# One unrolled stage for the second layer's projections, choice of experts and routing, in place of a looped stage and a stage behind it

## The chip, the cores and the metric

The kernel runs on one core of one Trainium2 chip. The metric is the device time of one execution in microseconds; lower is better. Engines are named PE (TensorE, matrix multiplies), DVE (VectorE), ACT (ScalarE), POOL (GpSimd) and SP (SyncE, which only issues DMA transfers here).

## The reference, cut to what matters

Two layers work on x of shape (8, 512, 128), so on 4096 tokens of 128 features. The change is in the second layer alone:

```
xn = layernorm(x)
# attention, 16 heads of 8
Q = rope(xn @ W_q.T); K = rope(xn @ W_k.T); V = xn @ W_v.T
s = softmax(causal(Q K.T / sqrt(8))) V @ W_o.T
# mixture of 64 experts, 4 per token
sel = sigmoid(xn @ expert_sel.T)            # (4096, 64)
sel_val, sel_idx = top_k(sel, 4)
out = sum over the 4 chosen e of sel_val * relu(xn @ keys[e]) @ values[e]
x = x + s * silu(out)
```

## The kernel before

The first layer (input projections, a recurrence of 512 steps, its own small mixture of 8 experts, an output projection) fills the first two thirds of the time and is not touched. The second layer runs these functions one after the other, each a block of its own that all engines enter and leave together:

- `phase_norm` leaves the normalised tokens in `s.xc`, 128 tokens on the partitions, in `NT` = 32 tiles. A batch b is `TQ` = 4 tiles.
- `phase_qkv` goes over the 8 batches in loops of two. For each batch DVE copies four tiles into `xs`, PE transposes them into `psT`, ACT copies them to `xT`, and PE multiplies: `psL` (scores of the 64 experts), `psP` (query and key, each plain and with swapped features) and `psV` (values). ACT takes exp of the scores into `sel` (L1465). DVE's `rotate` makes query and key (`qk`, L1355 to L1357, m = 0 for query and 1 for key). ACT and POOL split each into three bf16 parts, `parts` (ACT L1470 and L1475, POOL's `lower` L1497 and L1500), and SP writes the parts to the tensor `qk6` in HBM with seven transfers per batch (L1330, 1.5 MB), waits until they landed (L1333) and frees the slot. After each pair of batches DVE's `choose` finds the four best experts by four rounds of maximum, first place that has it, one-hot mask (`s.one`) and removal (L1368 to L1387).
- `phase_route1` turns the choice into rows of a table of slots (96 tiles of 128 rows, each tile for one expert, tokens in order of expert). Masks are added to `picks`, PE counts with a triangle and with ones, DVE runs a chain over the 32 tiles (L2146), finds where each expert starts by doubling (L2155, L2156), and gets the four `s.place` numbers of each token with four passes over 128x2048 elements (L2171 to L2173). ACT multiplies the tokens by their four weights at the same time (`gate`, L2188, 128 instructions).
- `phase_second` is attention with the experts in its middle. At its start SP loads `qk6`, and POOL scatters the weighted tokens with 128 indirect transfers to `rows1` by `s.place` (L1988). Later it gathers the results from `rows1o` by the same numbers (L2020).
- `phase_last` projects and stores.

Nothing reorders instructions: each engine runs its own queue as written, and waits on semaphores (`step(...)` of `Tally` issues an instruction and waits for it, `step.mark` issues it alone, `alternate` waits for the one ahead of it).

## Time and profile before

| | us |
|---|---|
| device time, median of 3 runs (lowest, highest) | 1972.76 (1968.92, 1981.47) |
| device time of the profiled execution | 1975.17 |
| its span from the first to the last instruction | 1973.6 |
| busy in the span: PE, DVE, ACT, POOL | 1293.2, 1236.8, 816.4, 948.1 |

The span is what the rows below lie in, with times counted from its start; the profiled execution's own time is 1.57 us more. A busy share over the whole span says little here, since the functions follow each other and each has another engine that it waits for. So the time has to be read by stretches: the second layer's projections and choice of experts lie from about 1224.6 to 1374, its routing from 1374 to 1422, and the rest of the second layer behind that.

### The profile page before, as it was taken

What the parts mean: (1) busy time and instruction counts of PE and PEld (TensorE: products, weight loads), DVE (VectorE), ACT (ScalarE), POOL (GpSimd) and SP (SyncE); (2) the same over time, 40 slices, a digit from 0 to 9 for tenths busy, and PEclk for the clock granted to TensorE, in tenths of its full rate; (3) what the DMA queues carried; (4) which work ended last, traced back from release to release, by engine and by line L of the source; (5) the groups of instructions that cost most, each with busy time, mean ns of one, the idle gap of its engine ahead of it and who ended that gap; (6) DMA issues with size and microseconds to landing.
All of it is one profiled execution on the core that took longest, in us unless ns stands there. A gap on an engine that the chain in (4) does not pass through costs nothing. (4 is left out here: it accounts for less than half of the span.)

```text
span 1973.6 us, 72897 instructions
## 1 busy us (share of the span) xinstructions
PE 1293.2 (66%) x26633; PEld 930.5 (47%) x26634; DVE 1236.8 (63%) x2404; ACT 816.4 (41%) x1278; POOL 948.1 (48%) x1122
## 2 busy tenths in 40 slices
PE   4600004499999999999995242541088877776887
PEld 2300003378888888888884232330033346662334
DVE  5586545356666666666665895788767741125885
ACT  3553431234444444444443111222636643334666
POOL 3438874345545555455551341221177734446773
PEclk9855556799999999999998555775569989998999
DMA  2044444735555565555554331232144579995562
GB/s 63 23 139 140 123 131 114 203 80 106 98 94 101 94 107 97 93 100 98 98 101 130 122 107 35 75 114 69 39 122 140 136 194 290 293 293 143 122 134 71
DMA packets 240123, 238.42 MB, mean 121 GB/s; under 512 B 29311, under 2 KB 210109, under 8 KB 240057
## 3 DMA queue, kind: packets, MB, share of 16 engines
q1 hardware_dynamic: 204425, 171.52, 36.2%
q0 software_dynamic: 21808, 53.48, 11.1%
q10 hardware_dynamic: 13824, 12.59, 2.1%
q8 instruction: 35, 0.57, 0.1%
q14 instruction: 31, 0.25, 0.0%
HBM read 146.90 MB, written 93.62 MB: 122 GB/s over the span
## 5 line engine op out<-in xcount | busy, mean ns | idle before, releaser
L838 DVE TENSOR_TENSOR c_aq<-c_q,c_a 128x256 f32<-128x256 f32 x1024 | 432.3, 425 | 243.0 <-PE c_q L776 215.6
L852 ACT ACTIVATE c_a<-c_args,c_half_ln 128x1024 f32<-128x1024 f32 x258 | 287.7, 1115 | 365.2 <-PE c_args L728 365.2
L776 PE MATMUL c_q<-c_aq,c_rot 64*64 64x128 f32 x8192 | 423.5, 272 | 0.8 <-issue 0.8
L789 PE MATMUL c_ys<-c_aq,c_cy 64*64 64x256 f32 x4096 | 315.5, 378 | 2.0 <-issue 2.0
L764 PE MATMUL c_q<-s_mv,s_st 64*64 64x128 bf16 x4104 | 258.0, 222 | 6.3 <-issue 1.5
L1928 ACT ACTIVATE a_pt<-a_psB 128x512 f32<-128x512 f32 (+1 forms) x352 | 184.8, 557 | 157.1 <-PE a_psB L1683 149.7
L1836 DVE TENSOR_REDUCE a_top<-a_psA 128x1 f32<-128x512 f32 (+3 forms) x352 | 211.9, 638 | 59.1 <-PE a_psA L1683 55.7
L776 PEld LDWEIGHTS c_q<-c_aq,c_rot 64*64 64x64 f32 x8192 | 228.4, 134 | 34.2 <-issue 0.6
L1663 PE MATMUL a_psA<-a_key,a_q 48*64 48x512 bf16 (+3 forms) x1024 | 152.1, 325 | 99.3 <-DMA a_key<-qk 44.3
L721 PE MATMUL c_args<-s_alog,c_sel 64*64 64x512 bf16 x1032 | 209.3, 383 | 8.9 <-DMA s_marg<-lnp 5.9
L728 PE MATMUL c_args<-s_marg,c_sel 56*64 56x256 bf16 x2064 | 205.8, 275 | 0.0
L879 POOL TENSOR_TENSOR c_rot<-c_eye_j,s_cos_c 128x512 f32<-128x512 f32 x64 | 67.0, 1047 | 255.3 <-PE c_ys L789 253.1
L764 PEld LDWEIGHTS c_q<-s_mv,s_st 64*64 64x64 bf16 x4104 | 151.1, 105 | 74.2 <-issue 28.3
L1663 PEld LDWEIGHTS a_psA<-a_key,a_q 48*64 48x64 bf16 x1024 | 67.2, 109 | 202.4 <-issue 193.8
L1087 PE MATMUL e_psX<-s_ident,e_x 80*128 80x80 f32 x16 | 3.3, 294 | 232.6 <-DMA e_wo<-wo 232.6
L1676 PE MATMUL a_psB<-a_q,a_key 49*64 49x512 bf16 (+3 forms) x1024 | 146.6, 322 | 1.9 <-ACT a_pt L1928 1.0
L789 PEld LDWEIGHTS c_ys<-c_aq,c_cy 64*64 64x64 f32 x4096 | 141.0, 133 | 6.6 <-issue 3.0
L2020 POOL DMA_INDIRECT s_xc<-rows1o,s_place x128 | 121.3, 947 | 46.4 <-issue 38.7
L1881 DVE TENSOR_SCALAR s_wide<-a_psB 128x512 f32<-128x512 f32 x48 | 33.2, 692 | 140.2 <-PE a_psB L1768 140.2
L1683 PE MATMUL a_psA<-a_mask,a_eye 64*64 64x128 bf16 x1024 | 113.3, 228 | 0.0
L1087 PEld LDWEIGHTS e_psX<-s_ident,e_x 80*128 80x128 f32 x16 | 2.1, 168 | 234.7 <-DMA e_wo<-wo 234.7
L1988 POOL DMA_INDIRECT rows<-s_wide,s_place x96 | 94.0, 980 | 32.5 <-issue 32.5
(304 smaller groups left out, 2889.9 us busy)
## 6 DMA issues: line engine op xcount, KB each, us to landing
hdp<-t_hparts SPq DMA_DIRECT2D x96, 128.0 KB
s_st<-st SPq DMA_DIRECT2D x128, 96.0 KB
s_mv<-hdp SPq DMA_DIRECT2D x128, 96.0 KB
s_mv<-hdp SPq DMA_DIRECT2D x256, 48.0 KB
rows<-s_zeros SPq DMA_DIRECT2D x32, 384.0 KB
a_q<-qk SPq DMA_DIRECT2D x64, 192.0 KB
a_key<-qk SPq DMA_DIRECT2D x64, 192.0 KB
s_wide<-rows POOLq DMA_DIRECT2D x48, 256.0 KB, 5.5
```

The source lines that it names most:

```text
L721: nc.tensor.matmul(args[64 * y:64 * y + 64, bank, :], sel[0:64, 0, 64 * y:64 * y + 64], flat(s.alog[:, :, :]), start=first, stop=not first ...
L728: ins = nc.tensor.matmul(args[64 * y:64 * y + 64, bank, c * DI:(c + 1) * DI], sel[64:120, 2 * bank + c, 64 * y:64 * y + 64], s.marg[64:120 ...
L764: ins = nc.tensor.matmul(q[64 * o:64 * o + 64, half, x, 0:P], st[64 * x:64 * x + 64, slot, u, pair, :], mv[64 * x:64 * x + 64, slot, u, o, ...
L776: ins = nc.tensor.matmul(q[64 * y:64 * y + 64, half, x, 0:P], rot[64 * x:64 * x + 64, slot, v, :], aq[64 * x:64 * x + 64, j % 4, y, cols], ...
L789: ins = nc.tensor.matmul(ys[64 * y:64 * y + 64, x, 0:DI], cy[64 * x:64 * x + 64, slot, y, 64 * v:64 * v + 64], aq[64 * x:64 * x + 64, j % ...
L838: nc.vector.tensor_tensor(aq[:, j % 4, :, cols], q[:, half, :, 0:P], a[:, j % RING_A, :, cols], ALU.mult).then_inc(aq_ready, 1)
L852: ins = nc.scalar.activation(a[:, at:at + 2, :, :].rearrange("p u y e -> p u (y e)"), args[:, :, :], ACT.Tanh, bias=half_ln2[:, 0:1], scal ...
L1663: ins = nc.tensor.matmul(psA[at:at + MQ, bank, lo:lo + w], q[0:KR, slot, h0 + j, qt * P + at:qt * P + at + MQ], key[0:KR, slot, h0 + j, 0: ...
L1676: ins = nc.tensor.matmul(psB[at:at + MQ, bank, lo:lo + w], key[UP:UP + KR + 1, slot, h0 + j, kt * P + at:kt * P + at + MQ], q[UP:UP + KR + ...
L1836: v.tensor_reduce(top[:, slot % 2, h0:h0 + hn, qt], psA[:, (slot * NG + g) % 2, 0:hn * w].rearrange("p (h w) -> p h w", w=w), AX.X, ALU.ma ...
L1928: nc.scalar.activation(pt[:, hg % 2, h0:h0 + hn, ROWS[kt]:ROWS[kt + 1]], psB[:, (hg * NG + g) % 2, 0:hn * w].rearrange("p (h w) -> p h w", ...
L2020: nc.gpsimd.indirect_dma_start(out=got[:, t % GOT, c, :], out_offset=None, in_=d["rows1o"], in_offset=bass.IndirectOffsetOnAxis(ap=s.place ...
```

## The change

`phase_qkv` and `phase_route1` become one function, `phase_choose`, written out without loops. All eight batches are first transposed (straight from `s.xc`, without the copies to `xs`) and scored, and DVE chooses at once: an instruction that gives the eight largest of 64 in order (`v.max`) and one that gives their places (`v.max_index`) per tile, 32 of each. The reciprocal is taken of the winners alone. The one-hot masks are made in bf16 for all tiles together, one scan over 2048 elements counts along the tiles of a partition (`runs`), and three groups of four matrix multiplies add up, in `psR`, the counts of the partitions ahead, the scan, and the start of the expert. DVE masks the sums and takes the top eight of each tile (32 more `v.max`), which are the places in order of expert, and sorts them back to the order of the choice with a rank. ACT's weighting of the tokens stands behind its eight exp in the queue and ahead of the splitting into parts. The rotations of batch 0 stand around the routing in DVE's queue, those of batches 1 to 7 behind it. SP does not wait for the transfers of `qk6` any more; ACT does, ahead of each reuse of a slot of `parts`. The slots of one expert are now filled partition by partition, where they were filled tile by tile.

```diff
-def phase_qkv(nc, d, s):
+def phase_choose(nc, d, s):
...
+        psT = k.ps("psT", [P, 2, 512])
+        psL = k.ps("psL", [P, 2, 512])
+        psR = k.ps("psR", [P, 4, 512])
...
+        gate_order = []
+        for t in range(NT + 1):
+            gate_order += [(t, c) for c in range(1, K1) if t < NT] + ([(t - 1, 0)] if t else [])
...
         @block.sync
+            sp.dma_start(sel_w[:, :], d["sel_w"]).then_inc(sel_in, 16)
+            sp.dma_start(number_f[:, :], d["number1"]).then_inc(table_in, 16)
+            sp.dma_start(tri_f[:, :], d["tri"]).then_inc(table_in, 16)
...
+            sp.dma_start(tile_no[:, :], d["tile_no"]).then_inc(loaded, 16)
+            for b in range(B):
+                sp.wait_ge(low, b * 2 + 2)
+                for m, i, at in ((0, 0, slice(0, 4, 3)), (0, 0, slice(5, 6)), (0, 1, slice(1, 5, 3)), (0, 2, slice(2, 3)),
+                                 (1, 0, slice(0, 3)), (1, 1, slice(3, 5)), (1, 2, slice(5, 6))):
+                    dst = d["qk6"][m, b:b + 1, at].rearrange("a c k h t -> (a k h) c t")
...
...
...
+                    sp.wait_ge(named, 1)
+                    sp.dma_start(d["expert_of"].rearrange("(p a) -> p a", p=P), expert_i[:, :]).then_inc(written, 16)
+                if b == 5:
+                    sp.wait_ge(written, 16)
+                    sp.dma_start(s.tile_expert[:, :], d["expert_of"].rearrange("(o t) -> o t", o=1)).then_inc(written, 16)
+            sp.wait_ge(written, 32)
+            for r in range(2):
+                sp.wait_ge(out[r], B // 2 * 112)
...
         @block.vector
+            def rotate(b, m):
+                r, ps = b % 2, (psT, psL)[m]
...
+                dve.wait_ge(projected, b * 2 + m + 1)
...
+                step.mark(v.tensor_tensor(qk[:, r, m, :], ps[:, 0, :], cos[:, :], ALU.mult))
+                step(v.tensor_tensor(prod[:, m, :], ps[:, 1, :], sin[:, :], ALU.mult))
+                v.tensor_tensor(qk[:, r, m, :], qk[:, r, m, :], prod[:, m, :], ALU.add).then_inc(qk_ready, 1)
+            for b in range(B):
+                dve.wait_ge(raised, b + 1)
+                step(v.tensor_scalar(sel[:, rows(b), :], sel[:, rows(b), :], -1.0, -1.0, ALU.mult, ALU.add))
+                for t in range(b * TQ, (b + 1) * TQ):
+                    v.max(most[:, t, :], sel[:, t, :]).then_inc(best, 1)
+                for t in range(b * TQ, (b + 1) * TQ):
+                    dve.wait_ge(best, t + 1)
+                    step.mark(v.max_index(idx8[:, t, :], most[:, t, :], sel[:, t, :]))
+                step(v.tensor_scalar(least[:, rows(b), :], most[:, rows(b), 0:K1], -1.0, None, ALU.mult))
+                v.reciprocal(s.chosen[:, rows(b), :], least[:, rows(b), :]).then_inc(chose, 1)
+            step.settle()
+            step(v.tensor_copy(idx[:, :, :], idx8[:, :, 0:K1].rearrange("p t c -> p c t")))
...
+            same = lambda out, c: v.tensor_tensor(out, number[:, :, :], idx[:, c:c + 1, :].to_broadcast([P, E1, NT]), ALU.is_equal)
+            step.mark(same(picks[:, :, :], 0))
+            step.mark(same(hot[:, 0], 1))
+            step(same(hot[:, 1], 2))
+            step.mark(v.tensor_tensor(picks[:, :, :], picks[:, :, :], hot[:, 0], ALU.add))
+            step.settle()
+            step.mark(same(hot[:, 0], 3))
+            step(v.tensor_tensor(picks[:, :, :], picks[:, :, :], hot[:, 1], ALU.add))
+            v.tensor_tensor(picks[:, :, :], picks[:, :, :], hot[:, 0], ALU.add).then_inc(picked, 1)
...
+            v.tensor_tensor_scan(flat(runs[:, :, :]), flat(fresh[:, :, :]), flat(picks[:, :, :]), 0.0, ALU.mult, ALU.add).then_inc(ran, 1)
...
+            rotate(0, 0)
+            dve.wait_ge(totalled, 1)
+            step(v.tensor_scalar(tiles[:, :], psT[:, 0, 0:E1], 1.0 / P, (P / 2 - 0.5) / P, ALU.mult, ALU.add))
+            step(v.tensor_scalar(tiles[:, :], tiles[:, :], ROUND, -ROUND, ALU.add, ALU.add))
+            step(v.tensor_tensor_scan(end[:, :], one_f[:, :], tiles[:, :], 0.0, ALU.mult, ALU.add))
+            v.tensor_tensor(start[:, :], end[:, :], tiles[:, :], ALU.subtract).then_inc(based, 1)
...
+            dve.wait_ge(ranked, 1)
+            for n in range(4):
+                es = slice(n * EB, (n + 1) * EB)
+                v.tensor_tensor(masked[:, es, :], psR[:, n, :].rearrange("p (e t) -> p e t", t=NT), picks[:, es, :], ALU.mult).then_inc(masked_all, 1)
+            dve.wait_ge(masked_all, 4)
+            for t in range(NT):
+                step.mark(v.max(slots8[:, t, :], masked[:, :, t]))
+            step.settle()
+            step(v.tensor_tensor(of_rank[:, :, :, :], is_rank[:, :, :, :], slots8[:, :, 0:K1].rearrange("p t k -> p k t").unsqueeze(1).to_broadcast(wide), ALU.mult))
+            step(v.tensor_reduce(place_f[:, :, :], of_rank[:, :, :, :].rearrange("p c k t -> p c t k"), AX.X, ALU.add))
+            step(v.tensor_scalar(place_f[:, :, :], place_f[:, :, :], -1.0, None, ALU.add))
+            v.tensor_copy(s.place[:, :, :], place_f[:, :, :].rearrange("p c t -> p t c")).then_inc(placed, 1)
...
+            v.tensor_copy(expert_i[:, :], expert[:, :]).then_inc(named, 1)
+            rotate(0, 1)
+            for b in range(1, B):
                 for m in range(2):
...
+                    rotate(b, m)
...
         @block.tensor
+            def project(b, m):
+                if b >= 1:
+                    pe.wait_ge(qk_ready, b * 2 - 1 + m)
+                for n in range(2):
+                    ins = nc.tensor.matmul((psT, psL)[m][:, n, :], w[:, 2 * m + n, :], xT[:, b, :], start=True, stop=True)
+                ins.then_inc(projected, 1)
...
+            turn(0)
+            turn(1)
+            pe.wait_ge(sel_in, 16)
+            for b in range(B):
+                score(b)
+                if b + 2 < B:
+                    turn(b + 2)
+            pe.wait_ge(loaded, 64)
+            pe.wait_ge(raised, B)
+            for m in range(2):
+                project(0, m)
+            def sums(lhs, rhs, first, last):
+                for n in range(4):
+                    ins = nc.tensor.matmul(psR[:, n, :], lhs[:, :], rhs(n), start=first, stop=last, skip_group_check=True)
+                return ins
+            es = lambda n: slice(n * EB, (n + 1) * EB)
+            pe.wait_ge(picked, 1)
+            pe.wait_ge(prepared, 5)
+            sums(before, lambda n: flat(picks[:, es(n), :]), True, False)
+            pe.wait_ge(ran, 1)
+            pe.wait_ge(qk_ready, 1)
+            nc.tensor.matmul(psT[:, 0, 0:E1], ones[:, :], runs[:, :, NT - 1], start=True, stop=True).then_inc(totalled, 1)
+            sums(ones, lambda n: flat(runs[:, es(n), :]), False, False)
+            pe.wait_ge(based, 1)
+            sums(ones, lambda n: start[:, es(n)].unsqueeze(2).to_broadcast([P, EB, NT]), False, True).then_inc(ranked, 1)
+            project(1, 0)
+            pe.wait_ge(masked_all, 4)
+            project_v(0)
+            for b in range(1, B):
+                if b > 1:
+                    project(b, 0)
+                project(b, 1)
+                project_v(b)
...
         @block.scalar
         def _(act):
+            act.wait_ge(table_in, 32)
+            nc.scalar.activation(number[:, :, :], over(number_f[:, :], NT), ACT.Copy).then_inc(numbered, 1)
+            for b in range(B):
                 act.wait_ge(turned, b + 1)
+                nc.scalar.activation(xT[:, b, :], psT[:, b % 2, :], ACT.Copy).then_inc(xT_ready, 1)
                 act.wait_ge(scored, b + 1)
+                nc.scalar.activation(sel[:, rows(b), :], half(psL, b % 2)[:, :, 0:E1], ACT.Exp, scale=-1.0).then_inc(raised, 1)
+            for t, c in gate_order:
+                if c == 1:
+                    act.wait_ge(chose, t // TQ + 1)
+                if c == 0:
+                    act.wait_ge(gated, gated_at(t, K1 - 1))
+                nc.scalar.activation(s.gated[:, c - 1, t, :] if c else s.xc[:, t, :], s.xc[:, t, :], ACT.Copy, scale=s.chosen[:, t, c:c + 1]).then_inc(gated, 1)
+            for b in range(B):
+                if b >= 2:
+                    act.wait_ge(out[b % 2], b // 2 * 112)
                 for m in range(2):
                     act.wait_ge(qk_ready, b * 2 + m + 1)
+                    nc.scalar.activation(parts[:, b % 2, m, 0, :], qk[:, b % 2, m, :], ACT.Copy).then_inc(high, 1)
                 act.wait_ge(v_projected, b + 1)
+                nc.scalar.activation(s.v[:, rows(b), :], half(psR, b % 2), ACT.Copy).then_inc(v_copied, 1)
                 for m in range(2):
                     act.wait_ge(rested, b * 2 + m + 1)
+                    nc.scalar.activation(parts[:, b % 2, m, 1, :], rest[:, b % 2, m, :], ACT.Copy).then_inc(mid, 1)
         @block.gpsimd
         def _(pool):
+            def lower(b):
+                r = b % 2
                 for m in range(2):
...
-def phase_route1(nc, d, s):
...
+        s.sent, = k.sems("sent")
-            s.v, s.o = k6.sb("v", [P, NT, D]), k6.sb("o", [P, NT, D])
+            s.v = k6.sb("v", [P, NT, D])
-            with ExitStack() as routing:
-                k7 = Scope(nc, routing, "s7")
-                s.one, s.number = k7.sb("one", [P, K1, NT, E1], BF16), k7.sb("number", [P, E1])
-                phase_qkv(nc, d, s)
-                phase_route1(nc, d, s)
+            phase_choose(nc, d, s)
+            s.o = k6.sb("o", [P, NT, D])
```

On DVE, at the start of the stage, two rotations and a first choice stand like this before (`q_qk` is `qk`, `q_low_no` and `q_best` are the choice's buffers):

```order
423 L1344 COPY q_xs<-s_xc 128x512
424 L1355 TENSOR_TENSOR q_qk<-q_psP,q_cos 128x512
425 L1356 TENSOR_TENSOR q_prod<-q_psP,q_sin 128x512
426 L1357 TENSOR_TENSOR q_qk<-q_qk,q_prod 128x512
430 L1344 COPY q_xs<-s_xc 128x512
431 L1368 TENSOR_SCALAR q_low_no<-q_sel 128x256 x2
432 L1370 RECIPROCAL q_sel<-q_low_no 128x256 x2
433 L1373 TENSOR_REDUCE q_best<-q_sel 128x4 x2
434 L1375 COPY s_chosen<-q_best 128x4 x2
435 L1378 TENSOR_TENSOR q_low_no<-q_sel,q_best 128x256 x2
```

On DVE, the last batch's choice and the routing behind it stand like this in the changed kernel (`q_most` and `q_idx` are the eight largest and their places):

```order
458 L1399 MAX q_most<-q_sel 128x8 x4
459 L1402 MAX_INDEX q_idx<-q_most,q_sel 128x8 x4
460 L1403 TENSOR_SCALAR q_least<-q_most 128x16
461 L1404 RECIPROCAL s_chosen<-q_least 128x16
462 L1406 CAST q_idx<-q_idx 128x128
463 L1409 TENSOR_TENSOR q_picks<-q_number,q_idx 128x2048
469 L1421 SCALAR_TENSOR_TENSOR q_runs<-q_fresh,q_picks 128x2048
470 L1390 TENSOR_TENSOR q_qk<-q_psT,q_cos 128x512
480 L1440 TENSOR_TENSOR q_masked<-q_psR,q_picks 128x512 x4
481 L1443 MAX q_slots<-q_masked 128x8 x32
```

The choice went ahead of all rotations, and of the rotations only batch 0's first half stands ahead of the routing's end (the row at L1421 is the scan).

On ACT, before, the parts of a batch follow its exp, and the weighting is alone in the second function:

```order
185 L1472 ACTIVATE s_v<-q_psV 128x512
186 L1475 ACTIVATE q_parts<-q_rest 128x512 x2
187 L1457 ACTIVATE q_xT<-q_psT 128x512
188 L1465 ACTIVATE q_sel<-q_psL 128x256
189 L1470 ACTIVATE q_parts<-q_qk 128x512 x2
229 L2188 ACTIVATE s_wide<-s_xc,s_chosen 128x128 x96
230 L2188 ACTIVATE s_xc<-s_xc,s_chosen 128x128 x32
```

On ACT, after, at the place where the last exp, the weighting and the first parts stand:

```order
197 L1537 ACTIVATE q_xT<-q_psT 128x512
198 L1539 ACTIVATE q_sel<-q_psL 128x256
199 L1547 ACTIVATE s_wide<-s_xc,s_chosen 128x128 x6
200 L1547 ACTIVATE s_xc<-s_xc,s_chosen 128x128
260 L1547 ACTIVATE s_xc<-s_xc,s_chosen 128x128 x2
261 L1554 ACTIVATE q_parts<-q_qk 128x512 x2
262 L1556 ACTIVATE s_v<-q_psR 128x512
263 L1559 ACTIVATE q_parts<-q_rest 128x512 x2
```

The 128 weighting instructions (L1547) moved ahead of all 40 instructions that make parts and values, so that the first part of batch 0 is behind them.

## Rows read from the trace of the kernel before

**Rows 1.** Busy time by stretch: PE, PEld, DVE, ACT, POOL, then granted PE clock, DMA share, GB/s.
```profile
1224.50:1246.00 21.50, 13.08 (x47) 8.96 (x48) 5.55 (x10) 6.52 (x11) 4.54 (x4) 0.66 0.14 45
1246.00:1374.00 128.00, 48.52 (x178) 30.48 (x176) 112.53 (x279) 24.89 (x46) 32.19 (x28) 0.69 0.29 99
1374.00:1422.00 48.00, 3.19 (x7) 1.04 (x8) 38.59 (x76) 37.58 (x128) 0.05 (x1) 0.50 0.01 2
...
30.00:50.00 20.00, 20.00 (x58) 10.36 (x58) 9.00 (x33) 9.11 (x33) 17.62 (x29) 1.00 0.00 0
```

**Rows 2.** In order of time, the stage's borders: start, us, engine, line, operation.
```profile
1225.05 0.35 SPq L1316 DMA_DIRECT2D q_w<-w_qkv  x1
...
1230.07 0.76 DVE L1344 COPY q_xs<-s_xc 128x512 f32<-128x512 f32 x2 [5.51 <-DMA s_number<-number]
...
1233.24 1.28 ACT L1465 ACT_TABLE_LOAD   x1
...
1421.94 0.35 SPq L1583 DMA_DIRECT2D a_mask_f<-mask  x1
```

**Rows 3.** Groups of instructions, 1224.5 to 1374: busy us, mean ns | idle before.
```profile
L1500 POOL TENSOR_TENSOR q_parts<-q_rest,q_parts 128x512 bf16<-128x512 f32 x16 | 18.6, 1186 | 0.0
...
L1357 DVE TENSOR_TENSOR q_qk<-q_qk,q_prod 128x512 f32<-128x512 f32 x16 | 15.8, 986 | 0.6
...
L1370 DVE RECIPROCAL q_sel<-q_low_no 128x256 f32<-128x256 f32 x8 | 13.4, 1714 | 0.0
...
L1355 DVE TENSOR_TENSOR q_qk<-q_psP,q_cos 128x512 f32<-128x512 f32 x16 | 11.0, 687 | 24.6 <-PE q_psP L1429 24.1 <-DVE s_one L1384 0.4
...
L1470 ACT ACTIVATE q_parts<-q_qk 128x512 bf16<-128x512 f32 x16 | 10.1, 630 | 38.2 <-DVE q_qk L1357 38.2
...
L1465 ACT ACTIVATE q_sel<-q_psL 128x256 f32<-128x256 f32 x8 | 3.0, 381 | 53.0 <-DVE s_one L1384 52.6 <-PE q_psL L1422 0.4
```

**Rows 4.** PE in order of time: the same eight passes, at two clocks.
```profile
1232.42 2.08 PE L1422 MATMUL q_psL<-q_sel_w,q_xT 128*128 128x128 f32 x8
...
1238.57 1.05 PE L1435 MATMUL q_psV<-q_w,q_xT 128*128 128x128 f32 x8
```

**Rows 5.** DVE in order of time: how close instructions that don't wait follow each other.
```profile
1256.07 0.76 DVE L1378 TENSOR_TENSOR q_low_no<-q_sel,q_best 128x256 f32<-128x256 f32 x2
1256.75 0.76 DVE L1380 SCALAR_TENSOR_TENSOR q_low_no<-q_low_no,s_number 128x256 f32<-128x256 f32 x2
...
1393.79 0.15 DVE L2155 COPY u_grown<-u_grown 128x1 f32<-128x1 f32 x1
1393.86 0.21 DVE L2156 TENSOR_TENSOR u_grown<-u_grown 128x63 f32<-128x63 f32 x1
```

**Rows 6.** Groups of instructions, 1374 to 1421.9 (the routing).
```profile
L2188 ACT ACTIVATE s_wide<-s_xc,s_chosen 128x128 f32<-128x128 f32 x96 | 28.1, 386 | 17.5 <-PEq L1292 17.5
...
L2171 DVE TENSOR_TENSOR u_sel<-u_low,s_one 128x2048 f32<-128x2048 f32 x4 | 9.2, 2292 | 0.1
...
L2146 DVE TENSOR_TENSOR u_low<-u_low,u_ps 128x64 f32<-128x64 f32 x31 | 6.9, 221 | 1.1
L2167 DVE TENSOR_TENSOR u_low<-u_low,u_ps 128x512 f32<-128x512 f32 x4 | 2.5, 682 | 0.0
...
L2134 DVE TENSOR_TENSOR u_picks<-u_picks,s_one 128x2048 bf16<-128x2048 bf16 x1 | 1.2, 1225 | 0.0
```

**Rows 7.** ACT in order of time: the weighting, both parts merged.
```profile
1374.23 28.13 ACT L2188 ACTIVATE s_wide<-s_xc,s_chosen 128x128 f32<-128x128 f32 x96 [17.46 <-PEq L1292]
...
1402.40 9.45 ACT L2188 ACTIVATE s_xc<-s_xc,s_chosen 128x128 f32<-128x128 f32 x32
```

**Rows 8.** DVE in order of time: first rotation of batches 0 and 1.
```profile
1237.05 0.69 DVE L1355 TENSOR_TENSOR q_qk<-q_psP,q_cos 128x512 f32<-128x512 f32 x1 [6.22 <-PE q_psP L1429]
...
1246.89 0.69 DVE L1355 TENSOR_TENSOR q_qk<-q_psP,q_cos 128x512 f32<-128x512 f32 x1 [5.04 <-PE q_psP L1429]
```

**Rows 9.** One batch's POOL work and its seven transfers; then SP's waits: us in total, times, longest.
```profile
1243.36 2.27 POOL L1500 TENSOR_TENSOR q_parts<-q_rest,q_parts 128x512 bf16<-128x512 f32 x2
...
1246.18 4.01 SPq L1330 DMA_DIRECT2D qk<-q_parts  x7
```
```profile
SPq L1333 <- DMA qk<-q_parts: 16.7, 8, 2.1
```

**Rows 10.** The scatter's rows by tile (ns min/median/max, first and last start), and the wait behind them.
```profile
L1988 POOL DMA_INDIRECT rows<-s_wide,s_place x96: 978/979/999, 1425.2 to 1590.3; - x96
...
  DMA rows<-s_wide,s_place: 1.6, 1
```

311 lines of the change are left out of this document (78 added, 233 removed).

## The prediction, made before the changed kernel was run

> **What bounds the kernel now.** I read the table of stretches first, because the functions follow each other and a share over the whole span mixes them. The reader should see that the second layer's projections and choice (1224.6 to 1374) keep DVE busy 88% of the main stretch and PE 38%, and that the routing (1374 to 1422) keeps DVE busy 38.6 of 48 us with PE, POOL and DMA nearly idle [rows 1]. So DVE sets both. The groups say with what: small passes over 128x256 elements, and a reciprocal of all 64 scores at 1.71 us each [rows 3]; in the routing, passes over 2048 elements at 2.29 us and a chain of 31 instructions [rows 6]. The waits of the others agree: ACT's exp sat idle 53.0 us in front of its next batch, until DVE's last mask of the choice was done [rows 3]. The stretch that the change replaces goes from the first load at 1225.05 to the first load of the attention at 1421.94, 196.9 us [rows 2]. What lies behind it is not edited, so I price the new stretch alone and shift the rest.
>
> **What goes.** The choice's small passes, the eight copies to `xs` and all of the routing's DVE work leave the path. The wait of 5.51 us for five loads at the start [rows 2] shrinks, since PE transposes straight from `s.xc`. One border between blocks goes. None of this is subtracted item by item; the new stretch is built up from its start.
>
> **Step 1, scores and choice.** ACT first waits for two small tables. They are among the first three loads where before all five had landed at 1230.07 [rows 2], so I take 1229. Then it spreads the expert numbers over 2048 elements: at most four times the 0.63 us of 512 [rows 3], taken as 2.1. With the first `xT` (0.6), the table load of 1.28 [rows 2] and the first exp of 0.38 [rows 3], DVE can start at 1233.4. From there a batch costs the loop ACT to PE to ACT 0.6 + 0.38 + about 0.3 of handovers + eight passes on PE, which took 2.08 us at 1.2 GHz and 1.05 us at 2.4 GHz [rows 4]: 2.3 to 3.4 us. DVE's own batch is 4 `max`, 4 `max_index` and three small instructions. The trace has none of the first two. From below, instructions that don't wait follow each other 0.34 us apart at 256 elements and 0.07 us apart behind a single element [rows 5], which makes 0.14 us at 64; from above, a waiting instruction of 64 elements takes 0.22 us [rows 6], and `max_index` could be two of these. I take 0.15 and 0.2 (the nearest rows are those that don't wait), and 0.9 us for the three others: 2.3 us, at most 3.5. The loop is the slower of the two, and I take 2.6: the last exp ends at 1251.6 and the last choice at 1254.
>
> **Step 2, ACT's 128 weightings.** They were hidden beside the routing and ended ahead of it. They ran 96 in 28.13 and 32 in 9.45 us [rows 7], so 37.6 us. Now they stand in ACT's queue ahead of the first part: 1251.6 + 37.6 = 1289. What is queued behind them is all 40 part and value copies, and POOL and SP wait for those.
>
> **Step 3, DVE's routing, beside step 2.** From 1254: the cast 0.3; seven passes over 2048 bf16 elements. An add of this size took 1.23 us [rows 6]; the four comparisons are taken the same, and from above 2.29 each as in f32 [rows 6]; 8.4 in all (12.7). The scan over 2048 has no row: not below 2.29 [rows 6], and from above the reciprocal's 1.71 for 256 [rows 3] times 8, 13.7. I take 4.4, two cycles where a pass takes one, since each element waits for the one before it. Then half a rotation, 3 x 0.7 = 2.1; PE's total and its handover 0.6; four small ones 1.0; three of the rank 1.9; waiting for PE's last four sums 0.6; four masked copies 2.5 [rows 6]; 32 `max` 4.8 at 0.15, taken as 5.8 for the stride; four of the places 1.9; four for the expert names 1.1; the other half rotation 2.1. Sum 32.7: 1286.7. So ACT, with 1289, is later by 2 us, and the routing is hidden by the weighting rather than the other way round. If DVE's instructions cost their upper ends without the scan's (choice 3.5 a batch, comparisons at 2.29, `max` 0.22), DVE is at 1233.4 + 28 + 39 = 1300; with the scan's upper end too, at 1310.
>
> **Step 4, the parts of eight batches, from 1289.** POOL has four passes of up to 1.19 us a batch [rows 3], 4.7 us; DVE six of 0.7, of which the two without PSUM stretched to 0.99 on the mean beside POOL [rows 3], 4.7 us; ACT five of 0.6, 3.1 us; PE eight passes of 512 and eight of 128 columns, four times 1.05 plus 1.05 at full clock, 5.3 us at most (the stretches overlap, so rather 4.4). What links them is the ring of two slots. With both rotations of a batch there, its parts are done 5.4 us after the first copy (0.7 and four times 1.19). Its transfers: POOL ended batch 0 at 1243.36 + 2.27 = 1245.6, the seven issues ran to 1250.2, and SP then waited 2.1 us [rows 9], so a slot is free 6.6 us after its last part. Two batches therefore take 5.4 + 6.6 = 12.0 us, 6.0 each. Batch 6 is done at 1289 + 5.4 + 36 = 1330.4, batch 7 4.7 us later at 1335.1, its transfers land at 1341.7, and with 0.5 us of border the attention starts at 1342.2 in place of 1421.94: 79.7 us less. In step 4 SP's transfers come out from behind the choice, where they cost nothing; only the last 6.6 us of them are bare.
>
> **The sum.** The profiled execution took 1975.17 us, 2.4 more than the median of the runs. 1975.2 - 79.7 = 1895.5 against its own time, and 1893 against the median.
>
> **A rule weighed.** In this trace a DVE instruction that does not need the one before it started 0.07 us after the start of one of 0.15 us, so while it still ran [rows 5]. The Trainium skill, page "VectorE: DVE Perf Modes", section "The DRAIN you can't avoid", says that the next operation waits for the pipe to empty even in a chain without semaphores, and excepts one that nothing holds. The pair in the row agrees with the exception; for `max` and `max_index` no row here shows which of the two holds. If they are held, the time is that of rival (a).
>
> **The rivals.** (a) *DVE is last ahead of the parts.* Every `max` and `max_index` pays its full duration, or a comparison or the scan takes a cycle or more per element. For it: no row shows these four operations. Against it: the neighbours of rows 5. Then the parts start at 1295 to 1310, and the time is 1899 to 1914. (b) *PE sets step 4 at the low clock.* Before, PE was granted 0.69 in this stage with 38% busy [rows 1], and the same eight passes of 128 columns took 1.05 or 2.08 us [rows 4]; the first two batches, with no choice between, came 9.84 us apart [rows 8]. At that pace the eight batches take 7 x 3.84 = 27 us more: 1920. Against it: PE's queue will be busy about 4.4 of 6.0 us, there are no copies and transposes to wait for, and in an early stretch with PE busy throughout the clock was 1.00 [rows 1]. (c) *Slower.* The slots of an expert are now filled partition by partition, so rows that one scatter or gather writes side by side before now lie apart. If each of the 256 indirect transfers then took longer than its issue slot, POOL would wait behind them. Issues were (1590.3 - 1425.2) / 126 = 1.31 us apart, the ones from `s.xc` between them counted [rows 10]. The point from which it decides is 80 / 256 = 0.31 us beyond that for each; at 0.41 us, 1.72 us a transfer, the kernel takes 1893 + 105 = 1998. Against it: only 1.6 us were waited after the last of 128 [rows 10], so a transfer lands about as fast as the next is issued, and its 128 rows go to many experts in either order. (d) *The stage gets shorter but the rest grows*, by a changed state of the clock or the queues at its entry: rows can't exclude a few us, and it would have to be 60 us to matter for the verdict.
>
> **How the numbers follow.** Forecast 0.66, with 1881 to 1905 as its own spread (from below: parts at the 4.7 us of POOL alone and ACT 1 us earlier, 1884, less some us of spread between runs; from above: the loop of step 1 at 3.4 us a batch, 6 us more, and the rest spread and handovers). Rival (a) 0.18; rival (b) 0.10; (c) 0.02; the rest 0.04, most of it between 1916 and 1950. The range 1880 to 1916 holds the forecast and (a), and leaves out (b) and (c) with the rest. One per cent, about what a measurement of this kernel can tell from no change, is 20 us. Faster by over 1% is everything but (c) and a part of the rest: 0.96; within 0.02; slower 0.02.
>
> **What the profile of the changed kernel would show.** Step 1: the last exp at 26.5 us from the stage's start, `max` starts 0.15 us apart. Step 2: ACT without a gap through 37.6 us of weighting, and its first part at +64. Step 3: the last routing instruction on DVE ahead of that; the scan near 4.4 us. Step 4: first parts 6.0 us apart, ACT waiting for the transfers of the batch before the last, the PE clock near 1. Attention's first load at +117. It is wrong if the first part comes later than +78, if parts are further than 7 us apart, or if the stretch from there to the end is not the old 551.7 us to within 5.

## The result, and the profile of the changed kernel

The changed kernel takes 1895.98 us (median of four runs, 1893.37 to 1899.76); the kernel before, run beside it, took 1976.7. The ratio is 0.9597, 95% interval 0.9557 to 0.9637: faster by 4.0%. The profiled execution took 1895.62 us, with a span of 1893.3.

The stretches of the changed kernel, with the columns of [rows 1]: choice, routing, parts, and the rest.

```profile
1221.20:1247.00 25.80, 18.11 (x101) 14.87 (x102) 18.22 (x125) 12.15 (x26) 0.00 (x0) 0.79 0.13 40
1247.00:1282.30 35.30, 13.25 (x33) 5.24 (x32) 32.99 (x70) 35.30 (x123) 0.00 (x0) 0.68 0.00 0
1282.30:1337.50 55.20, 30.47 (x106) 15.58 (x104) 31.03 (x39) 23.00 (x41) 40.50 (x32) 0.87 0.69 228
1337.50:1893.30 555.80, 429.75 (x6336) 254.01 (x6336) 306.73 (x547) 271.20 (x529) 319.46 (x354) 0.92 0.65 175
```

In the second row ACT is busy in all of its 35.3 us and DVE in 33.0: the weighting and the routing run side by side. They did so before as well, ACT for 37.6 and DVE for 38.6 of 48.0 us [rows 1]; what is new is that the routing is the shorter of the two, so that the weighting sets the length. In the third the transfers work 69% of the time and POOL 73%, where before the same work was spread over the 128 us of the looped stage [rows 1].

The borders of the stage and its inner stamps, in order of time (start, us, engine, line, operation), as in [rows 2]:

```profile
1221.38 0.34 SPq L1343 DMA_DIRECT2D q_sel_w<-sel_w  x1
1224.25 1.91 ACT L1534 ACTIVATE q_number<-q_number_f 128x2048 bf16<-128x2048 f32 x1 [8.22 <-DMA q_tri_f<-tri]
1228.88 0.38 ACT L1539 ACTIVATE q_sel<-q_psL 128x256 f32<-128x256 f32 x1 [0.93 <-PE q_psL L1475]
1231.92 0.38 ACT L1539 ACTIVATE q_sel<-q_psL 128x256 f32<-128x256 f32 x1 [2.17 <-PE q_psL L1475]
...
1244.64 0.38 ACT L1539 ACTIVATE q_sel<-q_psL 128x256 f32<-128x256 f32 x1 [1.25 <-PE q_psL L1475]
1244.92 1.85 ACT L1547 ACTIVATE s_wide<-s_xc,s_chosen 128x128 f32<-128x128 f32 x6
...
1282.29 1.14 ACT L1554 ACTIVATE q_parts<-q_qk 128x512 bf16<-128x512 f32 x2
...
1337.81 0.36 SPq L1658 DMA_DIRECT2D a_mask_f<-mask  x1
```

From 1221.38 to 1337.81 are 116.4 us, in place of 196.9: 80.5 less. Around the stage, in code that is the same in both, the kernel came to it 3.7 us earlier (1221.38 against 1225.05), and from attention's first load to the end it took 1893.3 - 1337.81 = 555.5 us against 551.7. The two nearly cancel.

DVE in the changed kernel: the first batch's choice; the scan; the last top-eight of the routing; and the end of the second rotation, which is the last that ACT needs.

```profile
1229.62 0.61 DVE L1399 MAX8 q_most<-q_sel 128x8 f32<-128x64 f32 x4
1230.14 0.07 DVE L1402 MATCH_VALUE_LOAD q_idx<-q_most,q_sel 128x8 f32 x1
1230.20 0.22 DVE L1402 FIND_INDEX8 q_idx<-q_most,q_sel 128x8 uint32<-128x64 f32 x1
1230.34 0.07 DVE L1402 MATCH_VALUE_LOAD q_idx<-q_most,q_sel 128x8 f32 x1
...
1250.79 1.23 DVE L1413 TENSOR_TENSOR q_picks<-q_picks,q_hot 128x2048 bf16<-128x2048 bf16 x1
...
1255.70 4.42 DVE L1421 TENSOR_TENSOR_SCAN q_runs<-q_fresh,q_picks 128x2048 bf16<-128x2048 bf16 x1
...
1263.89 1.02 DVE L1434 TENSOR_REDUCE q_rank<-q_above 128x128 f32<-128x512 bf16 x1
...
1268.49 5.49 DVE L1443 MAX8 q_slots<-q_masked 128x8 f32<-128x64 f32 x32
...
1278.88 0.69 DVE L1392 TENSOR_TENSOR q_qk<-q_qk,q_prod 128x512 f32<-128x512 f32 x1
```

DVE is ready at 1278.88 + 0.69 = 1279.57, and ACT begins the first part at 1282.29: ACT is later, by 2.7 us.

What the engines waited for while the parts were made, 1282 to 1338 (us in total, times, longest), and the groups of that stretch, with the columns of [rows 3]:

```profile
ACT q_parts L1554 <- DMA qk<-q_parts: 15.2, 6, 4.1
```
```profile
L1570 POOL TENSOR_TENSOR q_parts<-q_rest,q_parts 128x512 bf16<-128x512 f32 x16 | 20.8, 1320 | 0.0
L1567 POOL TENSOR_TENSOR q_rest<-q_qk,q_parts 128x512 f32<-128x512 f32 x16 | 20.0, 1273 | 102.1 <-ACT q_parts L1554 102.1
```

Of the eight batches' first copies, six waited for a slot of the ring (the two slots of `parts`, used in turn). They were not evenly spaced: the eight come 6.26 us apart on the mean, the single distances run from 3.5 to 8.7 us. Two of them, and the end of the batch whose slot the second one waits for, on ACT and on POOL:

```profile
1294.50 1.15 ACT L1554 ACTIVATE q_parts<-q_qk 128x512 bf16<-128x512 f32 x2 [3.67 <-DMA qk<-q_parts]
...
1314.44 1.15 ACT L1554 ACTIVATE q_parts<-q_qk 128x512 bf16<-128x512 f32 x2 [4.14 <-DMA qk<-q_parts]
```
```profile
1303.63 2.71 POOL L1570 TENSOR_TENSOR q_parts<-q_rest,q_parts 128x512 bf16<-128x512 f32 x2
```

That slot came free 8.1 us after its last part (1306.34 to 1314.44).

The scatter, which answers to [rows 10], is unchanged:

```profile
L1579 POOL DMA_INDIRECT rows<-s_wide,s_place x96: 977/978/998, 1341.0 to 1507.7; - x96
...
  DMA rows<-s_wide,s_place: 1.6, 1
```

### The profile page after: what moved, and what is told of

The parts are those of the page before. It is cut to its first block and busy times, and to the rows that moved or that the text cites. A ratio compares the mean times of both kernels' runs of the same rounds, so it can differ in the third digit from the quotient of the medians.

```text
span 1893.3 us, 72375 instructions
## 1 busy us (share of the span) xinstructions
PE 1287.4 (68%) x26639; PEld 920.8 (49%) x26639; DVE 1161.3 (61%) x2273; ACT 817.4 (43%) x1279; POOL 950.4 (50%) x1122
```

## The experiments

Each run is read by three lengths of its profiled execution: the span up to the stage's first load, the stage (from there to attention's first load), and the rest. The first and the third are the same code in all. "Ratio" is to the kernel before, run on the same chip; e1 to e4 ran on one chip, e5 to e8 on another and e9 on a third.

| run | ahead | stage | behind | median us (lowest, highest) | ratio, 95% interval |
|---|---|---|---|---|---|
| before | 1225.05 | 196.9 | 551.7 | 1976.7 | 1 |
| changed | 1221.38 | 116.4 | 555.5 | 1895.98 (1893.37, 1899.76) | 0.9597, 0.9557 to 0.9637 |
| e1 top eight alone | 1226.62 | 147.0 | 545.0 | 1924.99 (1920.18, 1929.79) | 0.9769, 0.9730 to 0.9808 |
| e2 no overlap | 1223.76 | 146.8 | 554.4 | 1928.95 (1922.99, 1933.36) | 0.9781, 0.9737 to 0.9824 |
| e3 copies | 1223.31 | 113.5 | 557.2 | 1895.31 (1893.49, 1911.97) | 0.9635, 0.9576 to 0.9694 |
| e4 three slots | 1223.94 | 109.6 | 564.4 | 1896.15 (1890.94, 1907.11) | 0.9619, 0.9565 to 0.9672 |
| e5 spread on POOL | 1225.51 | 111.7 | 566.1 | 1897.58 (1886.83, 1911.65) | 0.9615, 0.9572 to 0.9657 |
| e6 two ahead | 1222.37 | 114.1 | 551.5 | 1896.16 (1888.63, 1908.50) | 0.9621, 0.9590 to 0.9652 |
| e7 all three | 1227.61 | 106.7 | 549.3 | 1889.68 (1881.95, 5325.27) | 0.9572, 0.9546 to 0.9598 |
| e8 changed again | 1223.20 | 116.2 | 557.6 | 1896.43 (1887.86, 1914.33) | 0.9620, 0.9582 to 0.9658 |
| e9 e4 and e5 | 1223.02 | 105.3 | 554.3 | 1889.45 (1880.66, 1896.69) | 0.9568, 0.9537 to 0.9599 |

One of the six executions of e7 took 5325.27 us, with a mean granted clock of 1.00; the ratio leaves it out, the median and the highest time do not, and nothing that was recorded shows why it was so long.

**e1: the new choice in the old frame.** The kernel before, with the top-eight instructions in the place of the four rounds; its looped stage is written out, its routing and the order of everything else stay.

```diff
+                    for q in range(TQ):
+                        step.alternate(v.max(most[:, r, q, :], sel[:, r, q, :]))
...
+                        step.alternate(v.max_index(idx8[:, r, q, :], most[:, r, q, :], sel[:, r, q, :]))
...
+                step.mark(v.reciprocal(s.chosen[:, both, :], least[:, :, :, :].rearrange("p r q c -> p (r q) c")))
...
                 for c in range(K1):
-                    for r in range(2):
-                        step.alternate(v.tensor_reduce(best[:, r, :], sel[:, r], AX.X, ALU.max))
...
+                    step.mark(v.tensor_tensor(s.one[:, c, both, :], number, over(idx_f[:, :, :, c].rearrange("p r q -> p (r q)"), E1), ALU.is_equal))
...
-            with dve.Fori(1, HB - 1) as i:
+            for i in range(1, HB - 1):
```

> The kernel before, with one part of the change alone: in its choice the four rounds of reductions are replaced by the instructions for the eight largest and their places, and the masks are compared from those places; DVE's loop of this stage is written out (two middle pairs), all else stays in its order, the separate routing too. Theory (DVE's choice sets the first stage, its instructions are what was dear): a pair of batches took 35.9 us of which 19.9 were the choice; the new choice is 16 top-eight instructions at 0.14 and 0.2, five small ones and four comparisons of 512 elements, about 6.5 us, so 13.4 us less for each of four pairs, 53.6; but the last seven transfers come out from behind it, about 4.5 us back. About 49 us less than before, 1927 on a base of 1976. Rival (the gain is the order and the overlap, not the instructions): other waits of the loop (transposes behind copies, PE at its low clock) take the place, at most 25 us less, 1951.

The stage lost 49.9 us, all of it ahead of the routing: this begins at 1326.61, so 100.0 us after the first load (149.2 before), and lasts 47.0 us (47.7).

```profile
1226.62 0.34 SPq L1317 DMA_DIRECT2D q_w<-w_qkv  x1
...
1326.61 0.36 SPq L2108 DMA_DIRECT2D u_tri_f<-tri  x1
...
1373.65 0.35 SPq L1577 DMA_DIRECT2D a_mask_f<-mask  x1
```

So the new choice is worth 50 of the 80.5 us without any new order. What of it comes from writing out DVE's loop, which e1 also does, no run separates. In the whole kernel 44.7 us are seen, 1969.64 to 1924.99, where the stretch ahead and the one behind moved too.

**e2: no overlap.** ACT's weightings wait for the places, so weighting and routing follow each other, which they do in neither kernel.

```diff
+            act.wait_ge(placed, 1)
             for t, c in gate_order:
```

> The changed kernel with one more wait: ACT's 128 weightings start only when DVE has the places, so weighting and routing follow each other. Theory (both hide each other, ACT ends last by 2.7 us): the places are ready 31.5 us after the last exp, so the first part comes 31.5 us later, and all of it is seen in the end: 1896 + 31.5 = 1927.5, minus up to 3 us because the first batches' rotations and projections are ready by then. Rival (the parts' stretch is set by something of its own, the rotations or PE): at most 10 us more, 1906.

The stage is 30.4 us longer than the changed kernel's, and ACT waited for 31.6:

```profile
ACT s_wide L1548 <- DVE s_place L1448: 31.6, 1, 31.6
```

So the overlap of the two is worth 30 us, and it had to be kept. It is not what the change gained, since ACT weighted beside DVE's routing before as well [rows 1]. That e1 lacks almost the same 30.6 us of the changed kernel's gain is a coincidence. Where these 30.6 us lie is read from the two stages' lengths:

| us | e1 | changed |
|---|---|---|
| projections, scores, choice and parts | 99.99 | 23.64 + 55.52 = 79.16 |
| routing and weighting, side by side | 47.04 | 37.27 |

For the changed kernel these are the time up to the end of the last exp (1245.02), from there to the first part (1282.29), and from there to attention's first load. So 20.8 us came from the new order of the first row's work, and 9.8 from the cheaper routing: in e1 it is DVE that ends last there (1373.19 against ACT's 1364.27), in the changed kernel ACT. This is an account of lengths. No run takes the new routing alone or the new order alone, so how the 20.8 us divide between the loop, the missing copies to `xs` and the parts made in one go stays open.

**e3: copies instead of weightings.** Eight copies of 128x1536, not multiplied by the weights (that part of the computation is left out), so ACT is free early.

```diff
-            for t, c in gate_order:
...
-                nc.scalar.activation(s.gated[:, c - 1, t, :] if c else s.xc[:, t, :], s.xc[:, t, :], ACT.Copy, scale=s.chosen[:, t, c:c + 1])
+            act.wait_ge(chose, B)
+            for b in range(B):
+                nc.scalar.activation(s.gated[:, :, rows(b), :], s.xc[:, rows(b), :].unsqueeze(1).to_broadcast([P, K1 - 1, TQ, D]), ACT.Copy)
```

> The changed kernel with the weighting left out: 8 copies of 128x1536 replace the 128 instructions (the weights are not applied, the tokens of the first choice are not touched), so ACT has 12 to 13 us here in place of 37.5. It shows who is next. Theory (DVE's routing ends 2.7 us ahead of ACT): the first part of key in batch 0 comes at DVE's end, +58.3 us from the stage's start in place of +60.9, batch 0 is done 3 to 4 us earlier since its query parts are already made; 1892 to 1893, and no more. Rival (ACT is the bound of the whole stage by far): 15 us less or more, 1881.

The stage is 2.9 us shorter and no more. ACT in order of time shows what is late next, DVE's second rotation behind the routing:

```profile
1249.13 11.10 ACT L1543 ACTIVATE s_wide<-s_xc 128x1536 f32<-128x1536 f32 x8 [2.14 <-DVE s_chosen L1404]
...
1282.03 0.63 ACT L1550 ACTIVATE q_parts<-q_qk 128x512 bf16<-128x512 f32 x1 [17.37 <-DVE q_qk L1392]
```

So ACT sets the start of the parts by its weightings, and DVE is ready only 3 us sooner. More than 3 us are to be had there only from both. The median, 1895.31 us, did not reach the 1892 to 1893 expected; a gain of 3 us can't be seen in whole times that spread over 18 us.

**e4: a ring of three slots.**

```diff
+RP = 3
...
-        parts = k.sb("parts", [P, 2, 2, 3, L], BF16)
+        parts = k.sb("parts", [P, RP, 2, 3, L], BF16)
...
-                if b >= 2:
-                    act.wait_ge(out[b % 2], b // 2 * 112)
+                if b >= RP:
+                    act.wait_ge(out[b % RP], b // RP * 112)
```

> The changed kernel with three slots of parts in place of two. Theory (the ring of two and the 6.6 us from last part to landed transfers set the pace of 6.26 us a batch): the pace falls to POOL's own 4 passes, 5.0 us with the stretch beside DVE, so 7 x 1.2 = 8 us less: 1888. ACT's 15.2 us of waits for transfers go to under 3. Rival one (transfers are at their bandwidth, 340 GB/s of 1.57 MB is 4.6 us a batch, and three in flight only slow each other): 3 us less at most. Rival two (DVE and POOL hold each other up, so the pace stays at 6): no change, 1896.

The stage is 6.8 us shorter, for 8 expected, and ACT does not wait for a transfer any more. POOL in order of time, while the parts are made:

```profile
1292.54 2.72 POOL L1573 TENSOR_TENSOR q_parts<-q_rest,q_parts 128x512 bf16<-128x512 f32 x2
1295.22 2.72 POOL L1570 TENSOR_TENSOR q_rest<-q_qk,q_parts 128x512 f32<-128x512 f32 x2
...
1300.58 2.73 POOL L1570 TENSOR_TENSOR q_rest<-q_qk,q_parts 128x512 f32<-128x512 f32 x2
```

From its first pass on it has no gap, and its batches come 5.36 us apart (1295.22 to 1300.58), four passes that start 1.34 us apart. So the ring was what held the changed kernel at 6.26 us; behind it stands POOL, whose passes beside DVE take 1.35 us and not up to 1.19 as in [rows 3]. The whole time did not fall with the stage, 1896.15 us for the 1888 expected: in the profiled execution the stretch behind it was 564.4 us. Whether this belongs to the edit is what e8 asks.

**e5: the spread of the numbers on POOL.**

```diff
-            act.wait_ge(table_in, 32)
-            nc.scalar.activation(number[:, :, :], over(number_f[:, :], NT), ACT.Copy).then_inc(numbered, 1)
...
         @block.gpsimd
...
+            pool.wait_ge(table_in, 32)
+            nc.gpsimd.tensor_copy(number[:, :, :], over(number_f[:, :], NT)).then_inc(numbered, 1)
```

> The spread of the router's numbers over the tokens (128x2048, f32 to bf16, 1.91 us on ScalarE in the changed kernel's trace, standing there ahead of the first exp) is done by GpSimd instead. Theory: ScalarE is the first link of the stage's head, so the first exp and everything behind it come 1.9 to 3 us earlier; the comparisons that need the numbers start 20 us later than the spread could end, so GpSimd's longer time is hidden. Stage from its first load to attention's first load 113.5 to 114.5 us, against 116.4. Rival: the head is held by TensorE at its low clock or by the loads, and the stage stays at 116.4 to within 1.

111.7 us: 4.7 less, more than the 2 to 3 expected. ACT's first `xT` in e5:

```profile
1226.68 0.60 ACT L1535 ACTIVATE q_xT<-q_psT 128x512 f32<-128x512 f32 x1 [6.51 <-PE q_psT L1466]
```

It comes 1.2 us into the stage (first load at 1225.51), 3.5 us earlier than in the changed kernel (1226.07 - 1221.38 = 4.7): 1.9 for the spread, and 1.6 because ACT no longer waits for the two tables to land, but for PE's first transposes. The rest is TensorE's. PE in order of time, first the changed kernel, then e5:

```profile
1226.79 2.05 PE L1475 MATMUL q_psL<-q_sel_w,q_xT 128*128 128x128 f32 x8 [3.42 <-ACT q_xT L1537]
...
1229.80 2.08 PE L1475 MATMUL q_psL<-q_sel_w,q_xT 128*128 128x128 f32 x8
```
```profile
1227.45 2.08 PE L1475 MATMUL q_psL<-q_sel_w,q_xT 128*128 128x128 f32 x8
...
1230.49 1.16 PE L1475 MATMUL q_psL<-q_sel_w,q_xT 128*128 128x128 f32 x8 [0.49 <-ACT q_xT L1535]
```

In the changed kernel PE stood still for 3.42 us behind its transposes, waiting for ACT, and the first two batches both ran at the lower level. In e5 PE went through without that stop, and the second batch already took 1.16 us: one batch fewer at 1.2 GHz, 0.9 us. With it the last exp is 4.4 us earlier. The other traces go the same way, though not by a fixed amount: behind a stop of 3.3 to 3.5 us the second batch took 1.8 to 2.1 us in all six traces that have one, and without it 1.16 in e5 and e9 and 1.67 in e7.

**e6: two batches ahead.** Batches 0 and 1 are rotated ahead of the routing, and their parts are split between the weightings.

```diff
             step.settle()
+            dve.wait_ge(loaded, 64)
+            for b in range(2):
+                for m in range(2):
+                    rotate(b, m)
             step(v.tensor_copy(idx[:, :, :], idx8[:, :, 0:K1].rearrange("p t c -> p c t")))
...
+            cuts = (0, 16, 32, len(gate_order))
+            for n in range(3):
+                for t, c in gate_order[cuts[n]:cuts[n + 1]]:
+                    weigh(t, c)
+                if n < 2:
+                    split(n)
+            for b in range(2, B):
+                split(b)
```

> Batches 0 and 1 are rotated ahead of the routing, and their parts are split between the weightings (after 16 and after 32 of the 48 weightings left), so the first two of the eight transfers' groups leave while the weightings still run. Theory: at the end of the weightings only six batches of 6.3 us are left instead of eight, while rotation ahead of the routing delays the routing by some 5 us that the weightings cover only in part: stage 106 to 110 us instead of 116.4. Rival: VectorE, which ended only 2.7 us ahead of ScalarE in the changed kernel, becomes the last, since its four more rotations push the routing behind the weightings: stage 114 to 118 us.

The length is the rival's, 114.1 us, 2.3 less, but not by its cause. ACT in order of time, in e6, at the end of the weightings:

```profile
1292.60 0.69 ACT L1550 ACTIVATE s_xc<-s_xc,s_chosen 128x128 f32<-128x128 f32 x2
1293.18 1.23 ACT L1557 ACTIVATE q_parts<-q_qk 128x512 bf16<-128x512 f32 x2
```

ACT goes from the last weighting to batch 2's first copy without idle time, so DVE did not become the last: it had the first half of batch 2 ready at 1291.82, and the second at 1293.75, just when ACT needed it. What is late is ACT's own queue. The two batches split between the weightings took 4.9 and 5.4 us of it (1250.23 to 1255.10, 1259.77 to 1265.14), copies and waits together, and the theory has no term for that. Batch 2's first copy begins 70.8 us into the stage, against 73.1 in the changed kernel (1294.50): 2.3 us earlier, which is the whole gain.

DVE's routing was slowed all the same. DVE and POOL in order of time, in e6:

```profile
1261.51 2.06 DVE L1417 TENSOR_TENSOR q_picks<-q_picks,q_hot 128x2048 bf16<-128x2048 bf16 x1
```
```profile
1260.46 4.11 POOL L1579 TENSOR_TENSOR q_rest<-q_qk,q_parts 128x512 f32<-128x512 f32 x2 [3.25 <-ACT q_parts L1557]
1264.54 4.22 POOL L1582 TENSOR_TENSOR q_parts<-q_rest,q_parts 128x512 bf16<-128x512 f32 x2
```

An add that took 1.23 us with POOL idle (L1413 of the changed kernel, above) takes 2.06, and POOL's pass takes 2.06 instead of 1.16. The Trainium skill, page "SBUF — State Buffer", section "Who interferes with whom", says that VectorE and GpSimd share one pair of ports, that this is an exclusive lock, and that nothing else on the engines' side contends. These rows agree as far as they go: both engines slow down together and keep one step of 2.06 us, each 0.8 to 0.9 us longer than alone. A step is shorter than the two passes one behind the other, 1.23 + 1.16 = 2.39 us, so some 0.3 us of them still ran together.

**e7: all three edits (e4, e5, e6).**

> The three-slot ring of the parts, the spread on GpSimd and the two batches ahead together. Theory: the gains of the stage add up: 6.8 us measured for the ring, 2 to 3 for the spread, 6 to 10 for the two batches: stage 97 to 103 us, and a time 13 to 19 us below the changed kernel's if what follows the stage stays as long as it was. Rival: the stage is shorter by as much, but the stretch behind attention's first load is longer than the changed kernel's 555.5 us by a good part of it, as with the three-slot ring alone (564.4 us): a time within 6 us of the changed kernel's.

106.7 us: 9.7 less than the changed kernel's, and outside the 97 to 103 expected. The gains do not add up, as 6.8 + 4.7 + 2.3 = 13.8; e9 below shows which of them does not. In the whole time the median is 6.8 us below that of the changed kernel on the same chip (e8), less than the 13 to 19 expected. The rival does not hold either, as the stretch behind was 549.3 us, shorter and not longer than the 555.5 of the first trace.

**e8: the changed kernel once more.**

> The changed kernel itself once more, without an edit, beside the three others. Theory: what the profiled runs showed outside the stage (first load of the stage at 1221.4 to 1226.6 us, and 545 to 564 us behind attention's first load, in code that no kernel altered) varies from one execution to the next; here too the stage is 116.4 us to within 1 while the two stretches around it differ by several us from the 1221.4 and 555.5 of the first trace. Rival: each kernel has its own fixed lengths there, and both stretches come back to within 1 us; then the 564.4 us behind the three-slot ring's stage belong to that edit.

The stage came out at 116.2 us, within 0.2 of the first trace, while the two stretches around it moved by 1.8 and 2.1 us. In its six executions the whole time went from 1887.86 to 1914.33. So the unedited parts have no fixed length, though 2.1 us are not yet the 9 to 11 us by which e4 and e5 are longer there. What made the rest of e4 and e5 long is seen in the windows of 50 us that begin 500 us behind attention's first load. Before, changed kernel, e4, e5:

```profile
1921.90:1971.90 50.00, 40.54 (x570) 24.75 (x570) 30.29 (x53) 31.88 (x62) 18.92 (x20) 1.00 0.24 68
```
```profile
1837.80:1887.80 50.00, 43.52 (x587) 26.29 (x583) 28.39 (x51) 32.64 (x64) 19.83 (x21) 0.93 0.20 55
```
```profile
1833.50:1883.50 50.00, 44.35 (x441) 20.61 (x430) 18.09 (x35) 24.35 (x47) 17.00 (x18) 0.65 0.10 28
```
```profile
1837.20:1887.20 50.00, 43.91 (x472) 19.81 (x469) 19.06 (x36) 24.63 (x47) 18.89 (x20) 0.67 0.12 31
```

TensorE had a granted clock of 0.65 and 0.67 there and did 441 and 472 matmuls, where the first two did 570 and 587. The fall in e4, in windows of 10 us (PE busy, granted clock, DMA share, GB/s):

```profile
1823.50:1833.50 10.00, 8.35 (x176) 1.00 0.62 133
1833.50:1843.50 10.00, 8.11 (x161) 1.00 0.21 55
1843.50:1853.50 10.00, 9.46 (x93) 0.58 0.21 55
```

PE had been busy 81 to 84% at 2.4 GHz, and then ran at 1.2 GHz. At the same place of the changed kernel PE was as busy, and its clock dipped and came back:

```profile
1837.80:1847.80 10.00, 8.43 (x145) 0.83 0.25 60
```

Two edits 500 us upstream, different ones, show the long fall, and e9, which holds both, does not (554.3 us behind). The single executions say more, by their mean granted clock. Of the six of e5, three took 1886.83 to 1890.29 us at 0.856 to 0.858, and three 1904.87 to 1911.65 us at 0.846 or 0.847. The six of e8, the changed kernel without an edit, run from 1887.86 us at 0.860 to 1914.33 us at 0.843. So a low clock and a long time come to some executions of one and the same kernel, and no run shows them as a price of the edit. Why they come to these is open.

**e9: the ring and the spread together.**

> The three-slot ring and the spread on GpSimd together, without the two batches ahead. Theory: the stage had lost 6.8 us with the first, 4.7 us with the second, and the two batches ahead cost as much at VectorE as they save at the end (stage 114.1 us with them alone, 106.7 us with all three): here the stage is 104 to 106 us, no longer than with all three. Rival: the two batches ahead are worth their 2.3 us in this company too, and the stage is 108 us or more. In the whole time either is within 10 us of the changed kernel's, because the stretch behind the stage has differed by 17 us between runs of equal code there.

```profile
1223.02 0.34 SPq L1346 DMA_DIRECT2D q_sel_w<-sel_w  x1
...
1328.33 0.36 SPq L1661 DMA_DIRECT2D a_mask_f<-mask  x1
```

105.3 us, 11.1 less than the changed kernel's: the two gains of 6.8 and 4.7 add up, and the two batches ahead on top of them (e7) cost 1.4. It has the shortest stage and the lowest median, 1889.45 us. That this is less than the changed kernel's is not shown by the whole times, whose ratios to the kernel before overlap in their intervals (0.9568 against 0.9597 and 0.9620); the stage's lengths show it, one trace of each edit against two of the changed kernel that agree within 0.3 us.

## Why the prediction was right, and which of its steps were off

It named 1893 us against 1895.98 measured, and 79.7 us less for the stage against 80.5. The mechanism held: one stage in place of two, the routing now shorter than the weighting beside it, and then the parts at the ring's pace. In the steps:

| step | predicted | measured |
|---|---|---|
| DVE's first choice, from the stage's start | +8.4 | +7.9 |
| a batch of the choice loop | 2.6 | 2.12, the first 3.04 |
| last exp done | +26.5 | +23.6 |
| 128 weightings | 37.6 | 37.5 |
| first part | +64 | +60.9 |
| routing on DVE, both halves of rotation 0 in it | 32.7 | 32.5 |
| the scan | 4.4 | 4.42 |
| ACT later than DVE | 2 | 2.7 |
| parts, per batch | 6.0 | 6.26 on the mean, 3.5 to 8.7 |
| PE clock in the parts | near 1 | 0.87 |
| attention's first load | +117.2 | +116.4 |
| the stretch behind | 551.7 | 555.5, again 557.6 |

**The head was nearly right by luck.** The two small tables had landed 2.9 us into the stage, where I took 4, and the spread was 0.2 us cheaper. Against that I had the first exp follow the table load of 1.28 us; in truth it waited for PE's first scores, which took 2.05 us at 1.2 GHz and ended 0.9 us behind the table load. I had left that pass out of the head.

**The choice loop was over-sized.** I took a value between both clocks for all eight batches. Seven intervals: one of 3.04 us, six of 2.12, which are 0.59 + 0.38 + 1.16 less their overlaps. This is 2.4 of the 2.9 us by which the last exp was earlier than I had it; the other 0.5 are the head's. `max` at 0.13 and `max_index` at 0.195 us apart were a little cheaper than the 0.15 and 0.2 taken, and not on the path.

**The routing's sum was right with errors inside that cancel.** The comparisons, the adds and the scan came as priced; the top eight of the routing took 5.5 us for 5.8, and the waits for PE 0.8 for 1.2. Against that the three instructions of the rank took 2.2 us for 1.9 and the four of the places 2.6 for 1.9; each group has one sum over four elements, which alone took 1.02 us.

**The parts' pace was under-sized.** Seven intervals of 0.26 more are 1.8 us, and the tail brings it to 55.5 us from the first copy to attention's load instead of 53.2. The form was right, since the slot wait is there (15.2 us of ACT's) and three slots remove it. Both terms of the pace were low. From the first copy to the last part, batches 2 to 7 took 5.8 us on the mean for 5.4, because POOL's pass takes 1.30 us on the mean beside DVE, for the 1.19 of [rows 3]. And a slot came free 6.0 to 8.1 us after its last part, 6.9 on the mean, for 6.6. The sign that I had named, parts further than 7 us apart, is not met by the mean, but two of the seven distances are longer (8.7 and 8.2 us); it should have been tied to the mean.

**What cancelled.** 3.1 us early at the first part and 2.3 us late behind it leave the 0.8 us by which the stage is shorter than predicted. The stretch ahead was 3.7 us shorter and the one behind 3.8 us longer, and neither was in the sum. That the whole time came within 3 us is in part luck, since equal code spread over 26 us in e8; the stage's length is what bears the mechanism out.

**The condition on the stretch behind.** I had written that the prediction is wrong if it isn't the old 551.7 us to within 5. The first trace is within, e8 is 5.9 off. The condition itself was too tight: over the eleven profiled executions the same code took 545.0 to 566.1 us.

**The rivals.** (a) DVE last ahead of the parts: not so in the changed kernel, though by 2.7 us only. ACT waited for DVE in e3, where the weighting was short. (b) PE at the low clock through step 4: the granted clock was 0.87 there, lower than the 1 that I expected, but the pace follows from slots and POOL, as e4 shows. (c) The scatter: same durations, same 1.6 us behind it. (d) A grown rest: within what equal code varies by.

**The rule weighed.** The four `max` of the first batch started 0.13 us apart while a single one lasts 0.21 (group below), and FIND_INDEX8 started 0.06 us behind the MATCH_VALUE_LOAD of 0.07 that it needs. So they fell under the exception for instructions that nothing holds, of the Trainium skill, page "VectorE: DVE Perf Modes", section "The DRAIN you can't avoid", and the trace agrees with it. The group's row, 1229 to 1247:

```profile
L1399 DVE MAX8 q_most<-q_sel 128x8 f32<-128x64 f32 x32 | 4.8, 214 | 0.3
```

## What to carry to other kernels

Build a rewritten stage up from its start, engine by engine, and name who is second: here ACT was ready 2.7 us after DVE, so less work for ACT alone could bring about 3 us there, and less for DVE alone nothing. A run that takes an overlap away prices the overlap, not the change: look first whether the kernel before had it too. Here it did, and the 30 us of e2 are no part of the 80. Work that is moved into the gaps of another engine's queue is not free if that queue has no gaps, as ACT's had none in e6. And where the unedited parts move by several us from run to run, judge an edit of that size by the length of its own stage, not by the whole time.

## What the runs showed of the hardware that was not expected

- The scan ran at 4.42 us for 2048 elements, 2.16 ns each, and a bf16 comparison of the same 2048 at 1.23 us; 32 `max` of 64 elements from one tensor with a stride started 0.17 us apart, and those over 64 neighbouring ones 0.13.
- `max_index` shows as two instructions, 0.07 and 0.22 us long, and a pair costs 0.195 us.
- A sum over four elements that lie 32 apart took 1.02 us for 512 inputs in bf16 and 1.03 in f32, where an elementwise pass of 512 in bf16 took 0.42 (L1433) and one in f32 0.69.
- POOL and DVE slow each other down: 1.23 to 2.06 us (a bf16 add over 2048), 0.69 to 1.45 us (an f32 add of two SBUF tensors over 512), and 1.16 to 1.35 or 2.06 us on POOL's side.
- POOL spread 128x2048 f32 to bf16 in 1.94 us, ACT in 1.91; I had expected POOL to be the slower.
